# A graph network on one core: the edge scores of the first mean pass are shared out anew among GpSimd, VectorE and TensorE

**Trace summary.** How to read it: one execution, slowest core, us unless ns; L and a number is a source line. 1 busy time by engine, 2 the same in 40 slices (tenths; PEclk the granted TensorE clock), 3 DMA queues, 4 the chain that set the end, 5 groups by cost and what they waited for, 6 DMA issues and landing times. The chain is left out here.

```text
span 2344.6 us, 43212 instructions
## 1 busy us (share of the span) xinstructions
PE 1828.0 (78%) x13175; PEld 1421.1 (61%) x13175; DVE 1436.1 (61%) x4926; ACT 997.2 (43%) x2598; POOL 972.7 (41%) x998
## 2 busy tenths in 40 slices
PE   5688777777777569999665888894678788849997
PEld 4566666666666546677563665674556566626664
DVE  5566666666666689899456443544664444464556
ACT  2444444444444466566304554552065455431100
POOL 4666565565655300000156666614566666020000
PEclk8799998998998879999757998996589899979998
DMA  6655565555555035545362111103521111134442
GB/s 189 188 166 162 157 171 164 180 159 160 166 167 159 24 94 177 183 165 184 115 142 57 41 36 36 39 15 99 126 55 38 36 37 41 41 116 188 187 173 92
DMA packets 145072, 276.88 MB, mean 118 GB/s; under 512 B 28295, under 2 KB 88333, under 8 KB 141556
## 3 DMA queue, kind: packets, MB, share of 16 engines
q1 hardware_dynamic: 105102, 191.71, 25.3%
q0 software_dynamic: 35456, 79.88, 12.8%
q10 hardware_dynamic: 4278, 2.42, 0.4%
HBM read 228.82 MB, written 45.08 MB: 117 GB/s over the span
## 5 line engine op out<-in xcount | busy, mean ns | idle before, releaser
L1023 POOL DMA_INDIRECT gated_rows<-p_tab,src_idx x416 | 428.5, 1030 | 301.9 <-DVE gated_pre L1193 184.8
L1387 POOL DMA_INDIRECT ring<-table,src_idx x384 | 376.5, 981 | 232.1 <-issue 93.0
L1193 DVE TENSOR_TENSOR gated_pre<-bank,gated_rows 128x512 f32<-128x512 f32 x208 | 142.2, 684 | 179.1 <-remote 97.6
L2230 PE MATMUL bank<-counts,mean_xs 128*128 128x416 bf16 (+2 forms) x1350 | 219.4, 321 | 32.0 <-DVE mean_xs L1718 32.0
L1052 PE MATMUL bank<-gated_wide_q,gated_comb 128*128 128x256 f32 x832 | 238.6, 413 | 2.2 <-issue 2.2
L1566 PE MATMUL bank<-attention_counts,h_sb 128*128 128x232 f32 (+1 forms) x900 | 204.4, 352 | 34.3 <-issue 20.4
L1566 PEld LDWEIGHTS bank<-attention_counts,h_sb 128*128 128x128 f32 x900 | 161.4, 196 | 109.3 <-issue 35.5
L1121 ACT ACTIVATE gated_sig<-gated_pre 128x512 f32<-128x512 f32 x208 | 131.1, 630 | 203.5 <-DVE gated_pre L1193 161.7
L1554 PE MATMUL bank<-attention_wide_a,scratch 128*128 128x300 f32 x448 | 172.4, 468 | 56.0 <-ACT scratch L1501 32.6
L1621 DVE TENSOR_TENSOR attention_counts<-attention_counts,bank 128x25 f32 x206 | 40.4, 196 | 266.1 <-ACT attention_counts L1531 235.4
L1555 PE MATMUL bank<-attention_wide_b,scratch 128*128 128x400 f32 x448 | 200.7, 532 | 1.0 <-issue 1.0
(11 more groups left out here) (417 smaller groups left out, 4050.4 us busy)
## 6 DMA issues: line engine op xcount, KB each, us to landing
counts<-count_tabs SPq DMA_DIRECT2D x16, 2675.0 KB, 9.8
scratch<-in_edge_attr_dram SPq DMA_DIRECT2D x51, 512.0 KB, 4.2
count_tabs<-mean_counts SPq DMA_DIRECT2D x8, 2675.0 KB, 11.0
gated_relr<-rel_rows SPq DMA_DIRECT2D x104, 128.0 KB
gated_ids<-id_rows SPq DMA_DIRECT2D x26, 512.0 KB
gated_wide_q<-q_tab SPq DMA_DIRECT2D x208, 64.0 KB
attend_hot_lo<-low_hots SPq DMA_DIRECT2D x52, 256.0 KB
gated_ea<-in_edge_attr_dram SPq DMA_DIRECT2D x51, 256.0 KB
```

The costliest lines, as they stand in the source:

```text
L1023: pool.indirect_dma_start(out=rows[:, q % TICKS, c, :], out_offset=None, in_=p_tab, in_offset=bass.IndirectOffsetOnAxis(ap=src_idx[:, b, j ...
L1193: dve.tensor_tensor(flat(pre[:, q % 2, :, :]), PRE[q % 2][:, :], flat(rows[:, q % TICKS, :, :]), ALU.add).then_inc(pre_ready, 1)
L1387: pool.indirect_dma_start(out=rows[:, n % RING, j, :], out_offset=None, in_=table, in_offset=bass.IndirectOffsetOnAxis(ap=src_idx[:, gathe ...
L2230: mm = pe.matmul(BANKS_D[q % ND][:, 0:width], xs[l][:, m // 3, m % 3, :], counts[:, s % 2, m // 3, at:at + width], start=(m == 0), stop=(m ...
```

**Old kernel.**

| quantity | value |
|---|---|
| median of 3 runs | 2358.79 us (2358.01 to 2362.86) |
| the profiled execution: time, span in the trace | 2346.48 us, 2344.6 us |
| TensorE matmuls busy over the span | 1828.0 us (78%) |
| VectorE (DVE) busy | 1436.1 us (61%) |
| ScalarE (ACT) busy | 997.2 us (43%) |
| GpSimd (POOL) busy | 972.7 us (41%) |
| mean granted clock of TensorE | 0.883 of full speed |
| the phase of the change | about 830 to 1130 us of the span |

**Task.**

```
x = layernorm(x + L0(x, edges, edge_attr_64))          # gated messages
x = layernorm(x + L1(x, ...))                          # mean of neighbours
    agg = segment_sum(feat[src], dst) / deg
    h   = feat @ W_self + b_self + agg @ W_neigh
x = layernorm(x + L2(x, edges, edge_attr_128))         # two attention layers
    a_e = ea @ We @ att_e          # per edge and layer: dot product of 128
    alpha = leaky_relu(a_s[src] + a_d[dst] + a_e)      # softmax by dst ...
x = layernorm(x + L3(x, ...))                          # two mean layers
```

**Change tried.** Of 13 batches, TensorE keeps numbers 0, 3, 6 and 9. For the other nine (72 of 104 in all) GpSimd multiplies the whole batch, 2 layers x 4 x 128 elements a partition, with the broadcast weights in one tensor_tensor into one of two product buffers; VectorE sums each run of 128 in one tensor_reduce, four steps after the batch's own step. A ring slot is free again once GpSimd has multiplied it. ScalarE copies TensorE's scores out in one instruction per layer and half in place of two.

```diff
-    OWN = [i for i in range(10) if i % 2]
-    BY_PE = [i for i in range(SB_BATCHES) if i not in OWN]
-    assert BY_PE == [0, 2, 4, 6, 8, 10, 11, 12]
+    BY_PE = [0, 3, 6, 9]
+    OWN = [i for i in range(SB_BATCHES) if i not in BY_PE]
...
-            nothing, own_ready = sem("nothing"), sem("own_ready")
+            nothing, multiplied, own_ready = sem("nothing"), sem("multiplied"), sem("own_ready")
...
-            FLAG_AT, CLEAR_AT = 45, 40
+            FLAG_AT, CLEAR_AT, OWN_BACK = 45, 40, 4
...
-                return [n // SBP * len(OWN) + k for k, i in enumerate(OWN) if i * PAIRS == n % SBP]
+                return [k for k in range(NOWN) if min(own_batch(k) * PAIRS + OWN_BACK, NDD - 1) == n]
...
-                            reach(sp, own_ready, own_before(i + LB - ER))
+                            reach(sp, multiplied, own_before(i + LB - ER))
...
                 def _(pool):
+                    for n in range(NOWN):
+                        b = own_batch(n)
+                        pool.wait_ge(ea_in[b // LB % (ER // LB)], 16 * (b // ER + 1 + (2 if b // LB * LB + LB == NB else 0)))
+                        reach(pool, own_ready, n - 1)
+                        pool.tensor_tensor(prod[:, n % 2, :, :, :], ea128[:, b % ER, :, :].rearrange("p (l j) d -> p l j d", l=1).broadcast_to([P, 2, J, P]),
+                                           ae_w[:, :, :].rearrange("p l (j d) -> p l j d", j=1).broadcast_to([P, 2, J, P]), ALU.mult).then_inc(multiplied, 1)
...
-                            mixed, whole_j = 2 * len(OWN) * J, SB_BATCHES * J
-                            act.copy(to[:, :, 0:mixed].rearrange("p s (i c) -> p s i c", c=2 * J)[:, :, :, 0:J],
-                                     frm[:, :, 0:mixed].rearrange("p s (i c) -> p s i c", c=2 * J)[:, :, :, 0:J])
-                            ins = act.copy(to[:, :, mixed:whole_j], frm[:, :, mixed:whole_j])
+                            every = 3 * J * len(BY_PE)
+                            ins = act.copy(to[:, :, 0:every].rearrange("p s (i c) -> p s i c", c=3 * J)[:, :, :, 0:J],
+                                           frm[:, :, 0:every].rearrange("p s (i c) -> p s i c", c=3 * J)[:, :, :, 0:J])
...
-                        dve.wait_ge(ea_in[b // LB % (ER // LB)], 16 * (b // ER + 1 + (2 if b // LB * LB + LB == NB else 0)))
-                        reach(dve, own_ready, n - 1)
-                        for l in range(2):
-                            for j in range(J):
-                                ins = dve.scalar_tensor_tensor(out=prod[:, n % 2, l, j, :], in0=ea128[:, b % ER, j, :], scalar=1.0, in1=ae_w[:, l, :],
-                                                               op0=ALU.mult, op1=ALU.mult, accum_out=ae[:, l, b, j:j + 1])
-                        ins.then_inc(own_ready, 1)
+                        dve.wait_ge(multiplied, n + 1)
+                        dve.tensor_reduce(ae[:, :, b, :], prod[:, n % 2, :, :, :], AX, ALU.add).then_inc(own_ready, 1)
```

**Effect.** Run time went up by 5.3%.

The kernel took 2481.62 us after the change (10 runs, 2478.96 to 2484.39) against 2358.4 us before (10 runs). The ratio is 1.0527, 95% interval 1.051 to 1.0544: slower by 123 us. The profiled execution took 2472.24 us; its span is 2470.4 us, 125.8 us longer than before.

A forecast was written before the change was run, and what follows sets the result against it. Before the change VectorE and TensorE were taken to bind together, after it VectorE alone. The terms, 2359 + 15 (exchange) - 15 (waits) + 140 (multiplies), gave 2500 us, range 2425 to 2545 us.

The forecast's parts named there:

- What bounds the phase: Where the change acts, VectorE (27.40 of 30 us busy) and TensorE (28.45) bind together; relieving either alone gives little.
- VectorE's own exchange of work: VectorE loses 320 scalar_tensor_tensor, 71 us, gains 72 reductions, 86 us: 15 us more, about its present wait for TensorE.
- The price of the multiplies: Each of 72 GpSimd multiplies, about 2.6 us long, holds VectorE for 2.0 us: 144 us, entered as 140.
- The instruction that pays: VectorE meets each multiply with the next `lo`, which reads two operands from SBUF; each hold 2.0 us.
- A reduction beside a multiply: A multiply starts when a reduction frees its buffer, so it misses the reduction, estimated at 1.2 us, which might run on.
- The other side: Multiplies run unhindered beside VectorE, its TensorE waits vanish, reductions take 1.1 us: about 2348 us; chance of faster 0.10.
- The sum: Whole kernel: 2359 + 15 - 15 + 140 = 2500 us, with 0.85 chance of slower by over 0.2%.

The follow-up runs named there:

- a fill: Changed kernel, with GpSimd filling an unused buffer of 1,792 elements a partition with zeros in place of each multiply: 2391.92 us, ratio 1.025.

**Why the prediction was right, and where a step missed.**

The main cause of the measured outcome is that GpSimd's multiplies stop VectorE, which had little idle time left in the phase (25.8 of 288.4 us). In the phase the untouched instruction that makes `wide_a` went from 63.0 to 187.8 us in all, and the six large additions of the nodes' own term from 0.69 to 2.41 us each. With the multiply cut to 8 products and everything else in place, the kernel took 0.9937 of the kernel before, where the changed kernel takes 1.0527.

Point by point:

- **What bounds the phase.** The prediction said that VectorE and TensorE bind together and that relief of one alone brings little. Right: TensorE fell from 28.45 to 21.45 us busy in a 30 us stretch and nothing came of it, as VectorE was busy for all 30. Free of the multiplies' price, the whole change gained 0.6%. That relief of VectorE alone would bring little was not tried.
- **VectorE's own exchange of work.** Forecast: 71 us of multiply-and-accumulate go, 72 reductions of 1.2 us come, 86 us. Measured: 86.9 us at 1208 ns. The 15 us that this adds were to be given back by waits for TensorE that vanish. Those before `lo` went from 20.0 to 2.2 us, and more idle time than that went (see the sum).
- **The price of the multiplies.** Forecast: 72 x 2.0 us = 144 us, entered in the sum as 140, from additions of half the size that had held VectorE up in another phase of the kernel before. Measured: 124.8 us more on `wide_a` and about 12 us more on the 7 additions (14.5 us for six where there had been 4.2, and 2.4 us for the small seventh where there had been 0.3), 137 us together, 1.9 us a multiply. The multiply itself took a median of 2.39 us where 2.6 us was estimated; twice the 1.38 us that GpSimd took for 512 elements in that other phase would have been 2.8 us.
- **The instruction that pays.** This step missed. The prediction had VectorE meet the multiply with the next `lo`, because `lo` reads two operands from SBUF. In the trace `lo` has begun before the multiply starts, keeps its length (421 ns) and the next instruction, `wide_a`, stands in 61 of 72 cases, although it has only one tensor operand. When the multiply was started together with a reduction, `lo` was the one that stood (802 ns on average, `wide_a` 287 ns). The sum hardly depended on it, since with either instruction VectorE stands until the multiply ends.
- **A reduction beside a multiply.** The prediction gave its size on the ground that a multiply does not lie beside a reduction, which might run on. That it would is now shown: with the multiplies begun at the same time as a reduction, and no instruction added or removed, the ratio fell to 1.0281 and the reductions kept their 1.21 us.
- **The other side.** The strongest way to a faster kernel was put at 2348 us, 0.9954 of 2358.79. With the multiplies almost free it measured 0.9937 (0.9909 to 0.9965). So the case was sized well, and only its condition, that multiplies and VectorE do not hinder each other, does not hold here.
- **The sum.** 2500 us forecast, 2481.62 us measured. VectorE's stands were taken as 140 us, and 137 us were found. The term that was mis-sized is what the exchange gives back, 15 us in the forecast: between the first and the last copy of the counts 25.4 us of VectorE's idle time went. Of the 25.8 us that it had before, 17.8 lay before `lo` and 7.6 near the end, where VectorE had made its equalities and waited for TensorE's last products. On VectorE the groups add up to 137 + 87 - 71 = 153 us more work; its busy time grew by 151.4 us, and less the 25.4 us that is the 126.0 us by which the phase grew.

The Trainium skill, "SBUF — State Buffer", section "Who interferes with whom", states that VectorE and GpSimd share one pair of ports as an exclusive lock, that an instruction of VectorE with two inputs in SBUF meets only a GpSimd that reads, that one in a two-port mode meets any, and that a reduction meets none. The runs fit each of these: 2413 against 692 ns for the two-operand addition beside a multiply and beside a fill, `wide_a` stretched by both (903 and 657 ns on average, 283 to 303 without), reductions at 1202 to 1208 ns on average in all, also where 71 of them lay beside a multiply. That the equality of `wide_a` runs in a two-port mode is inferred from what holds it; no run here shows the mode itself.

**What to carry to other kernels.**

An idle GpSimd need not be free help for a full VectorE: look in the trace for a place where the two already overlap, and price each GpSimd instruction at its whole length, less what VectorE has under way that runs on (here 1.9 us of 2.39). If GpSimd must be used, start it when VectorE begins something it does not hold up, as the reductions here: one more wait brought the ratio from 1.0527 to 1.0281. And when two engines bind together, a move from one to the other is worth little even if it costs nothing: here 0.6%.

**What the runs showed that was not expected.**

GpSimd can be the one that stands. The multiply of 8 products took 211 ns at the least but 1602 ns in the median and up to 3284 ns. The timeline of that kernel:

```profile
1055.72 1.60 POOL L1845 TENSOR_TENSOR h_sb<-scratch,ae_w 128x8 f32<-128x8 f32 x1 [1.20 <-DVE ae L2004]
...
1057.18 1.20 DVE L2004 TENSOR_REDUCE ae<-h_sb 128x8 f32<-128x1024 f32 x1
...
1058.52 3.28 POOL L1845 TENSOR_TENSOR h_sb<-scratch,ae_w 128x8 f32<-128x8 f32 x1 [1.20 <-DVE ae L2004]
...
1061.65 1.20 DVE L2004 TENSOR_REDUCE ae<-h_sb 128x8 f32<-128x1024 f32 x1
```

Both end about 0.15 us after VectorE has begun a reduction (1057.32 and 1061.80): they stood through VectorE's equalities, back to back, until a reduction left the way free. The large multiply, started in the same place after a reduction, mostly got in ahead of `wide_a` instead.

The size does not decide which engine stands. Of the multiplies that began while a `lo` of usual length was under way, in the changed kernel and in that of the 8 products together, 55 began at most 215 ns after the start of the `lo`. All of these stood, among them one large one, the one of 5.42 us. The 60 that began 217 to 231 ns after it all got in ahead of the `wide_a`, among them four small ones, which took 256 to 258 ns. Why so few nanoseconds decide was not tried and stays open.
